# Output-norm steps carried across stage borders, one norm buffer, delta sums on GpSimd, and a new beginning of the delta stage

## The edit

1. Preparation and beginning of the delta stage. The projection weights are loaded before the small constants. ScalarE reads the loaded weights directly and scales them, and VectorE forms the low part from them in one instruction, without the scaled float32 copy. The input norm of sequence 0, with its transposes and cuts, is done inside the preparation block. The input norm of sequence 1 moves in between the convolutions of sequence 0. In the four chunks of sequence 0 the turned values and keys go to two other PSUM banks, and the differences of the next chunk no longer wait for VectorE's scaled keys.
2. Trips of the delta stage. The sum with the residual moves from VectorE to GpSimd, and the four applications of the input norm are spread over chunks 1 to 3.
3. Stage borders. The last output norm of the ternary stage and of the rope stage stops behind its statistics. GpSimd takes the root, and VectorE normalises and adds in the first trip of the next stage. The three later stages share one buffer for their outputs.

```diff
             def _(sp):
                 load_x(sp, 0, x_in, x_loaded)
+                sp.dma_start(a_log[:, :], a["A_log"].partition_broadcast(P)).then_inc(a_in, 16)
+                for k in range(KC):
+                    sp.dma_start(stage[:, k, :], w_v[k]).then_inc(w_in[k], 16)
                 for dst, src in small:
                     sp.dma_start(dst, src).then_inc(consts_in, 16)
-                for k in range(KC):
-                    sp.dma_start(stage[:, k, :], w_v[k]).then_inc(w_in[k], 16)
...
             def _(act):
-                act.wait_ge(consts_in, 16 * len(small))
+                ln.hi_cut.open(act)
+                act.wait_ge(a_in, 16)
                 act.activation(neg_a[:, :], a_log[:, :], ACT.Exp).then_inc(a_ready, 1)
                 for k in range(KC):
-                    act.wait_ge(wf_ready, k + 1)
-                    act.activation(w_hi[:, k, :], wf[:, k, :], ACT.Copy).then_inc(hi_ready, 1)
+                    act.wait_ge(w_in[k], 16)
+                    act.activation(w_hi[:, k, :], stage[:, k, :], ACT.Copy, scale=WS).then_inc(hi_ready, 1)
+                    if k == 0:
+                        ln.cut_hi(act, 0)
...
             def _(dve):
-                for k in range(KC):
-                    dve.wait_ge(w_in[k], 16)
-                    dve.tensor_scalar(wf[:, k, :], stage[:, k, :], WS, None, ALU.mult).then_inc(wf_ready, 1)
...
+                dve.wait_ge(x_loaded, 16)
+                ln.normalise(dve, 0)
...
                 for k in range(KC):
                     dve.wait_ge(hi_ready, k + 1)
-                    dve.tensor_tensor(w_lo[:, k, :], wf[:, k, :], w_hi[:, k, :], ALU.subtract).then_inc(lo_ready, 1)
+                    dve.scalar_tensor_tensor(out=w_lo[:, k, :], in0=stage[:, k, :], scalar=WS, in1=w_hi[:, k, :], op0=ALU.mult,
+                                             op1=ALU.subtract).then_inc(lo_ready, 1)
+                    if k == 0:
+                        ln.cut_lo(dve, 0)
...
-            def differences(i, c):
+            def differences(i, c, apart=False):
                 wait(pe, ev["rg_ready"], i, c + 1)
-                if c >= 1:
+                if c >= 1 and apart:
+                    wait(pe, ev["e_ready"], i, 2 * c)
+                elif c >= 1:
                     wait(pe, ev["vn_ready"], i, c)
                     wait(pe, ev["kd_ready"], i, c)
...
                 for c in range(TT):
-                    differences(0, c)
+                    differences(0, c, apart=True)
                     first_products(0, c, 0)
                     last_products(0, c, 0)
-                    turn_values(0, c, 0)
+                    if c == 0:
+                        wait(pe, ev["ex_ready"], 0)
+                    else:
+                        wait(pe, ev["vn_ready"], 0, c)
+                        wait(pe, ev["kd_ready"], 0, c)
+                    turn_values(0, c, 0, (re_ps, qs_ps))
...
+            def post_add(i):
+                pool.wait_ge(res_loaded, 16 * (i + 1) if isinstance(i, int) else i[0] * 16 + 16 * (i[1] + 1))
+                for t in range(TT):
+                    wait(pool, post.y_read, i, t + 1)
+                    pool.tensor_tensor(x_res[:, t, :], x_res[:, t, :], post.tmp[:, t, :], ALU.add).then_inc(post.x_done.sem, 1)
...
                 for c in range(TT):
                     if not last and c + 1 < TT:
                         decay_rows(nxt, c + 1)
+                    if not first and c == 0:
+                        post_add(prv)
                     squares(i, c)
...
-                front(0)
-                normalise(0)
-                ln.cut_lo(dve, 0)
                 for n in range(NPJ):
                     convolve(0, n, RING[n % 3])
+                    if seqs > 1 and n == 4:
+                        front(1)
+                    if seqs > 1 and n == 6:
+                        normalise(1)
...
-                if seqs > 1:
-                    front(1)
-                    normalise(1)
...
-                    if not first and c == 0:
-                        post_add(prv)
-                    if ahead and c == 1:
-                        normalise(at(i, 2))
+                    if ahead:
+                        for t in ((), (0, 1), (2,), (3,))[c]:
+                            if t == 0 and not first:
+                                wait(dve, post.x_done, prv)
+                            ln.apply(dve, at(i, 2), t)
...
+    def second_half(self, dve, i):
+        return self.steps(dve, i, [self.tmp[:, t, :] for t in range(TT)], None)[TT + 1:]
...
-                    for step in post_steps(i):
+                    for step in post_steps(i)[:TT + 1]:
                         step()
...
+            carried.rstd(pool, seqs - 1)
...
-                behind = [] if first else post_steps(i - 1)
+                behind = carried.second_half(dve, seqs - 1) if first else post_steps(i - 1)
```

More of the change, by code:

```diff
@@ L244, in __init__ @@
     def __init__(self, s, x_sb, half, under_root=1, tmp=None, x_at=None):
+        self.s = s
         self.x_at = x_at or (lambda i, t: x_tile(x_sb, i, t))
@@ L368, in delta_attention @@
         nroot = s.sb("nroot", [P, TT * GH], F32)
+        B = [s.ps(f"b{k}") for k in range(6)]
+        qs_ps, re_ps = s.ps("qs"), s.ps("recur")
+        ln = LayerNormFront(s, None, ident, half, banks=[re_ps, B[0], B[1], B[2]], x_at=lambda i, t: x_in[:, t, :])
         with ExitStack() as prep:
             z = Scope(nc, prep, "dq")
-            stage, wf = z.sb("stage", [P, KC, NW], F32), z.sb("wf", [P, KC, NW], F32)
+            stage = z.sb("stage", [P, KC, NW], F32)
             stage_o, wf_o = z.sb("stage_o", [P, GC, D], F32), z.sb("wf_o", [P, GC, D], F32)
@@ L382, in delta_attention @@
                      (pick[:, :, :, :].rearrange("p j e f -> p (j e f)"), a["delta_pick"]), (cols[:, :], a["delta_cols"]),
-                     (a_log[:, :], a["A_log"].partition_broadcast(P)), (dt_bias[:, :], a["dt_bias"].partition_broadcast(P))]
+                     (dt_bias[:, :], a["dt_bias"].partition_broadcast(P))]
             block = prep.enter_context(nc.Block())
@@ L404, in _ @@
                     pool.memset(head_of[e * GD:(e + 1) * GD, e:e + 1], 1.0).then_inc(made, 1)
+                pool.wait_ge(made, 5)
+                ln.rstd(pool, 0)
+            @block.tensor
+            def _(pe):
+                ln.turned.open(pe)
+                ln.transposes(pe, 0)
             @block.scalar
             def _(act):
-                act.wait_ge(consts_in, 16 * len(small))
+                ln.hi_cut.open(act)
+                act.wait_ge(a_in, 16)
                 act.activation(neg_a[:, :], a_log[:, :], ACT.Exp).then_inc(a_ready, 1)
                 for k in range(KC):
-                    act.wait_ge(wf_ready, k + 1)
-                    act.activation(w_hi[:, k, :], wf[:, k, :], ACT.Copy).then_inc(hi_ready, 1)
-                act.wait_ge(wf_ready, KC + 1)
+                    act.wait_ge(w_in[k], 16)
+                    act.activation(w_hi[:, k, :], stage[:, k, :], ACT.Copy, scale=WS).then_inc(hi_ready, 1)
+                    if k == 0:
+                        ln.cut_hi(act, 0)
+                act.wait_ge(wf_ready, 1)
                 act.activation(wo_hi[:, :, :], wf_o[:, :, :], ACT.Copy).then_inc(hi_ready, 1)
@@ L417, in _ @@
             def _(dve):
-                for k in range(KC):
-                    dve.wait_ge(w_in[k], 16)
-                    dve.tensor_scalar(wf[:, k, :], stage[:, k, :], WS, None, ALU.mult).then_inc(wf_ready, 1)
+                ln.lo_cut.open(dve)
+                dve.wait_ge(x_loaded, 16)
+                ln.normalise(dve, 0)
+                dve.wait_ge(a_ready, 1)
+                dve.tensor_scalar(neg_a[:, :], neg_a[:, :], -1.0, None, ALU.mult).then_inc(lo_ready, 1)
+                for k in range(KC):
+                    dve.wait_ge(hi_ready, k + 1)
+                    dve.scalar_tensor_tensor(out=w_lo[:, k, :], in0=stage[:, k, :], scalar=WS, in1=w_hi[:, k, :], op0=ALU.mult,
+                                             op1=ALU.subtract).then_inc(lo_ready, 1)
+                    if k == 0:
+                        ln.cut_lo(dve, 0)
                 dve.wait_ge(wo_in, 16)
@@ L468, in delta_attention @@
         S, t3 = s.sb("S", [P, GC, GD], F32), s.sb("t3", [P, GC, GD], F32)
-        B = [s.ps(f"b{k}") for k in range(6)]
-        qs_ps, re_ps = s.ps("qs"), s.ps("recur")
-        ln = LayerNormFront(s, None, ident, half, banks=[re_ps, B[0], B[1], B[2]], x_at=lambda i, t: x_in[:, t, :])
         post = LayerNormPost(s, None, half, tmp=ln.xln, x_at=lambda i, t: x_res[:, t, :])
@@ L646, in last_products, with turn_values @@
                 products(i, c, par, range(2, NG))
-            def turn_values(i, c, par):
+            def turn_values(i, c, par, banks=(B[0], B[1])):
                 wait(pe, ev["e_ready"], i, 2 * c + 2)
                 for k in range(GC):
-                    mm = pe.transpose(B[0][:, toks(k)], v[:, k, toks(c)], ident[:, :])
```

(56 more changed lines are left out.)

13 lines of the change are left out of this document (1 added, 12 removed).

## What the kernel has to compute

```python
x = x + layernorm(delta_attention(layernorm(x)))   # 6 heads of 64, conv of 4 taps, gated delta rule
x = x + layernorm(ternary_ffn(layernorm(x)))       # hidden 2048, ternary weights, relu squared
x = x + layernorm(rope_attention(layernorm(x)))    # 16 heads of 32, causal softmax
x = x + layernorm(fp4_ffn(layernorm(x)))           # hidden 1408, weights of 4 bits
```

## Baseline

| what | value |
|---|---|
| median of 3 runs | 3574.03 us (3571.44 to 3580.65) |
| the profiled execution: time, span | 3581.15 us, 3579.3 us |
| PE, VectorE (DVE), ScalarE (ACT), GpSimd (POOL) busy, share of the span | 85%, 69%, 34%, 25% |
| mean granted TensorE clock | 0.914 |
| delta stage, about | 0 to 1300 us |
| ternary stage, about | 1300 to 1917 us |
| rope stage, about | 1917 to 2887 us |
| fp4 stage, about | 2887 to 3579 us |

### Its profile

The page is one execution under the profiler, slowest core; times in us unless marked ns, Lnnn a source line. Parts: engine busy times, 40 slices in busy tenths (PEclk is TensorE's granted clock), DMA queues, the critical chain, the costliest instruction groups (busy, mean ns, idle before and its releaser), DMA issues. The chain is left out here.

```text
span 3579.3 us, 71842 instructions
## 1 busy us (share of the span) xinstructions
PE 3039.2 (85%) x27904; PEld 1699.8 (47%) x27904; DVE 2468.0 (69%) x4655; ACT 1231.2 (34%) x2278; POOL 890.5 (25%) x694
## 2 busy tenths in 40 slices
PE   4799999999998835999997888888888758999997
PEld 2577667677676722444443444444444313333332
DVE  4554755657556248888787667666766668899887
ACT  3133232342332124333332343334333424333343
POOL 0111311112113013777774111111111012111111
PEclk9799898999899557999999999999999879999999
DMA  2000100101000024000000000000000031000000
GB/s 88 13 13 3 37 25 15 37 2 37 25 2 25 25 82 165 1 0 0 0 0 22 1 2 2 2 2 1 2 2 1 1 82 33 12 12 23 12 12 24
DMA packets 37858, 75.38 MB, mean 21 GB/s; under 512 B 3896, under 2 KB 5944, under 8 KB 37560
## 3 DMA queue, kind: packets, MB, share of 16 engines
q1 hardware_dynamic: 37560, 71.20, 5.9%
HBM read 54.41 MB, written 16.78 MB: 20 GB/s over the span
## 5 line engine op out<-in xcount | busy, mean ns | idle before, releaser
L2543 PE MATMUL fp_part<-io_xT_hi,fp_w_gu 128*128 128x512 f16 x704 | 274.6, 390 | 75.0 <-ACT fp_g_acc L2586 38.6
L2544 PE MATMUL fp_part<-io_xT_lo,fp_w_gu 128*128 128x512 f16 x704 | 272.4, 387 | 0.0
L2129 ACT ACTIVATE ra_prob<-ra_t 128x512 f32<-128x512 f32 (+3 forms) x512 | 196.7, 438 | 164.8 <-PE ra_t L2008 160.9
L2239 DVE TENSOR_REDUCE ra_mx<-ra_s 128x1 f32<-128x128 f32 x448 | 194.1, 475 | 82.8 <-PE ra_s L1983 79.2
L1190 DVE SCALAR_TENSOR_TENSOR da_acc<-da_b,da_taps,da_acc 128x511 f32<-128x511 f32 (+2 forms) x216 | 160.3, 744 | 118.5 <-ACT da_acc L909 112.8
L2649 DVE SCALAR_TENSOR_TENSOR fp_g_acc<-fp_part,fp_gu_scl,fp_g_acc 128x512 f32<-128x512 f32 x264 | 195.6, 741 | 54.5 <-ACT fp_g_acc L2586 37.3
L2629 POOL TENSOR_TENSOR fp_h_lo<-fp_h,fp_h_hi 128x512 f16<-128x512 f32 x88 | 101.9, 1158 | 521.2 <-ACT fp_h_hi L2605 521.2
L1629 PE MATMUL tf_y<-tf_w,tf_h_hi 128*128 128x512 bf16 x512 | 195.5, 382 | 32.8 <-DVE tf_h_lo L1752 32.6
L1650 PE MATMUL tf_z<-io_xT_hi,tf_w 128*128 128x512 f16 x512 | 195.2, 381 | 9.9 <-PEq L1487 9.9
L1705 POOL TENSOR_TENSOR tf_sq<-tf_h 128x512 f32<-128x512 f32 x120 | 178.6, 1488 | 85.8 <-DVE tf_h L1747 84.6
L2649 DVE SCALAR_TENSOR_TENSOR fp_u_acc<-fp_part,fp_gu_scl,fp_u_acc 128x512 f32<-128x512 f32 x264 | 195.2, 739 | 0.0
(11 more groups left out here) (373 smaller groups left out, 8063.7 us busy)
## 6 DMA issues: line engine op xcount, KB each, us to landing
fp_words<-fp_words SPq DMA_DIRECT2D x33, 256.0 KB
da_x_in<-x SPq DMA_DIRECT2D x8, 1024.0 KB, 5.6
da_x_res<-x SPq DMA_DIRECT2D x8, 1024.0 KB, 5.5
mixed<-da_x_res SPq DMA_DIRECT2D x8, 1024.0 KB, 4.3
io_x<-mixed SPq DMA_DIRECT2D x8, 1024.0 KB, 13.3
out<-io_x SPq DMA_DIRECT2D x8, 1024.0 KB, 4.3
tq_stage<-W_fc_T SPq DMA_DIRECT2D x16, 256.0 KB, 5.2
tq_stage<-W_proj_T SPq DMA_DIRECT2D x16, 256.0 KB, 2.7
```

The lines of the kernel that those rows point to most:

```text
L2129: act.activation(wedge(j, e, k), t_ps[step(j, k, e) % RING][:, k * P:T], ACT.Exp, scale=SCORE_SCALE).then_inc(ev["exp_done"].sem, 1)
L2239: dve.reduce_max(mx[:, j % 2, t, e:e + 1], banks[e][:, 0:(t + 1) * P], AX).then_inc(ev["mx_ready"].sem, 1)
L2543: pe.matmul(out[:, :], codes, ln.hi[:, k, :], start=True, stop=False)
L2544: pe.matmul(out[:, :], codes, ln.lo[:, k, :], start=False, stop=True).then_inc(ev["part_ready"].sem, 1)
```

## Timing with the edit

Faster: a run takes 1.5% less time than it did.

| | before | after |
|---|---|---|
| median of 4 runs each | 3577.34 us (3571.44 to 3583.96) | 3525.64 us (3515.77 to 3532.75) |
| ratio, 95% interval | | 0.9853 (0.9819 to 0.9887) |
| profiled execution: time, span | 3581.15 us, 3579.3 us | 3520.64 us, 3518.8 us |
| mean granted TensorE clock | 0.914 | 0.925 |

The medians differ by 51.7 us, the two profiled executions by 60.5 us. The traces show where the 60.5 us lie; the medians are the better measure of what the change is worth, as one execution is one draw: the four runs of the changed kernel alone span 17 us. The main cause is the new beginning of the delta stage, which accounts for 36.8 of the 60.5 us.

The account below looks back on a forecast made before the run. The prediction took three places to be bound by chains of small steps, not TensorE's throughput. Beginning 31 us, trips 14 us and borders 3.5 us summed to 48.5 us less, so 3525 us, range 3506 to 3546 us.

Parts of the forecast that it names:

- The norm and the weights in the preparation: Beginning of the delta stage: preparation ends at about 29 us with the first projection just behind it, 15 us less.
- The norm of sequence 1 between the convolutions: Beginning: moving it frees GpSimd's root and saves TensorE's 9.35 us wait, less about 3 us in the convolutions: 6 us.
- The chunks of sequence 0: Beginning: chunks follow at 10.1 us, 3.6 of it TensorE's wait for scaled keys; without it three steps save 10 us.
- The sums moved to GpSimd: Delta trips, chunk 0: sums hold VectorE 3.46 us while TensorE waits; moving them nets 2 us a trip, 14 us.
- the spread norm: Delta trips: the input norm spread over chunks 1 to 3, its effect put near zero.
- The borders: Two stage borders: about 5.5 us leaves with root and scaling, VectorE redoes work next trip; 3 to 4 us for both.
- The strongest way to the other side: Chunk 0: GpSimd's sums slow VectorE, TensorE's clock stays low, 8 us in seven trips; beginning gains nothing: about 3627 us.

## Afterwards

### Why the prediction was right in its time, and where its terms were off

The forecast was 3525 us with a range of 3506 to 3546 us; measured were 3525.64 us. Its sum was 31 us for the beginning of the delta stage, 14 us for its trips and 3.5 us for the stage borders, 48.5 us in all, against a difference of the medians of 51.7 us. The main cause of the outcome is the new beginning of the delta stage: with that part alone put back the kernel took 3565.08 us, 39.4 us more than the changed kernel (32 us by the ratios to the kernel before, taken beside each). With both edits of the trips put back it took 3539.68 us, 14.0 us more, and with the borders put back 3530.46 us, 4.8 us more. The three add up to 58.2 us, somewhat over the 51.7 us, as medians of runs that spread by 7 to 30 us may. That the forecast came within 1 us is luck: the two profiled executions differ by 60.5 us, the four runs of the changed kernel span 17 us, and two terms were off.

**The norm and the weights in the preparation, 15 us.** The step said that the first projection would start just behind a preparation that ends at 29 us. It started at 29.54 us, 15.2 us earlier. Right.

**The norm of sequence 1 between the convolutions, 6 us.** The step said that GpSimd's root would no longer be held back, less 3 us in the convolutions. The lead grew by 7.3 us up to the first differences, and TensorE's wait for the decay rows fell from 9.35 to 0.20 us. Right.

**The chunks of sequence 0, 10 us.** The step said that only TensorE's wait of 3.6 us would leave each of three steps from one chunk to the next. This term was mis-sized: the four differences that begin the chunks took 30.5 us from first to last before and 15.6 us after, 14.9 us less. The wait did not vanish, a wait of 1.0 us for VectorE is left. But the wait had another price with it. A group of differences took 3.4 us at the lower clock and 1.8 us at the full one, and a group of twelve products 1.57 us for 2.4: once TensorE kept busy, its clock was at the full level from the second chunk on.

**The sums moved to GpSimd, 14 us, and the spread norm, near zero.** In each trip a sequence is worked through in chunks 0 to 3, and TensorE begins each chunk only when VectorE has formed its right side. The step said that the sums hold VectorE while TensorE waits, and that moving them would give 2 us a trip net. That mechanism was there. Before, TensorE waited 2.45 us ahead of chunk 1 and worked through that chunk at a mean granted clock of 0.66, 15.08 us in trip 1. With the sums on GpSimd that wait is 0.2 us at most in the trips 1 to 6 of each of the five kernels that have them there, and in trip 1 the chunk took 11.43 us with the norm still in one piece and 10.51 us with it spread. In the three kernels with the sums on VectorE, 14 of the same 18 trips have the wait of 2.45 us. The number held too (14.0 us by the run with both edits undone), but two of its terms did not.

First, the sums on GpSimd were to slow VectorE by a third to a half of 3.46 us, that is by 1.2 to 1.7 us. In trip 1 they slowed two operations on the way to the right side of chunk 0 by 2.1 us together and one behind it by 1.1 us. TensorE's wait there grew from 1.33 to 3.46 us, its clock fell, and chunk 0 took 14.74 us for 12.12. With the sums back on VectorE and the norm left spread, the same operations were short again, chunk 0 took 12.37 us, and the wait of 2.45 us with the low clock stood ahead of chunk 1: the kernel took 3529.37 us, only 3.7 us more than the changed one. So most of what the sums gave in chunk 1 they took in chunk 0.

Second, the spread norm was put near zero. Its net is small, but by luck, as it is two large terms of opposite sign. In one piece the norm holds VectorE for 3 us in chunk 1, behind which TensorE waited 2.2 us ahead of chunk 2 and fell to the lower clock in chunk 2; spreading it, with the sums already on GpSimd, took 16.6 us from the chunks (334.2 to 317.6 us in the traces, where kernels with the same trips differ by 9). But the fourth tile of the norm in chunk 3 then held all transposes of the next trip, and the gaps from the last output of a trip to the next clearing of the state grew from 106 to 123 us, 3.4 us in most trips. With the norm back in one piece the kernel took 3528.52 us, 2.9 us more than the changed one. With the fourth tile in chunk 2 the gaps were back at 107 us and the kernel took 3506.72 us, 18.9 us less than the changed one.

The two edits were added as if independent. Whether they are is open: undone one at a time they cost 3.7 and 2.9 us, undone together 14.0 us, but the 7.4 us between lie inside what the spread of the runs allows. What is shown is that the low clock goes with TensorE's waits and not with the residual's transfers: a chunk with a DMA share of 0.31 had a clock of 0.94, and one with a share of 0.01 a clock of 0.63. Why the clock falls behind one wait and not behind another is open: it fell behind one of 1.32 us in trip 0 of the changed kernel, and stayed at 1.00 behind one of 2.40 us at 1078.75 us of the same trace. No run here tries it.

The Trainium skill, "TensorE: Matmul & The Clock Gate", section "What's actually happening", says that the throttled level is TensorE's default state and that activity releases it. The rows of the trips agree: the granted clock fell to 0.50, the level of 1.2 GHz, behind TensorE's waits, and came back to 1.00 while it worked.

**The borders, 3 to 4 us.** The step said that about 5.5 us would leave each border and most of it come back in the next first trip, where VectorE is busy too. By the traces 5.4 and 4.4 us left, and 2.9 and 2.0 us came back, 4.9 us net. Right, a little low.

The strongest way to the other side, a clock held low in each chunk 0 at 8 us a trip, began to happen: in trip 1 chunk 0 had a clock of 0.65 for 1.00 before, and chunk 0 was 0.3 to 2.6 us longer in five of the trips 1 to 6. It cost no more, and chunks 1 and 2 got the full clock back.

### What to carry to other kernels

Where VectorE feeds a recurrent chain on TensorE, a stall costs more than its own length: it may drop TensorE's clock for the next chunk, so look at the clock by window before and behind each stall, and measure two repairs of the same chain together as well as one at a time. Work moved to GpSimd is not free beside VectorE's operations on two SBUF tensors (1.65 us for 0.56); a place where VectorE reads PSUM or idles looks better, which was not tried here. Before a small operation is put at the end of a stretch, ask who waits for the last of its kind: one tile of 0.54 us delayed sixteen transposes and cost 3.4 us a trip.

### What the runs showed of the hardware that was not expected

GpSimd's sum of two SBUF tensors delayed VectorE's operations even where these were tiny: a `tensor_scalar` on 24 elements a partition took 1.19 us for 0.18, and 0.18 us again with the sums back on VectorE.

The granted clock and the pace of the matmuls can disagree for a while. From 29.5 to 32.3 us of the changed kernel the windows give a clock of 1.00:

```profile
29.50:32.30 2.80, 2.76 (x9) 1.33 (x10) 1.53 (x2) 1.28 (x1) 0.00 (x0) 1.00 0.52 122
32.30:36.00 3.70, 3.70 (x23) 2.09 (x21) 0.00 (x0) 1.12 (x4) 0.00 (x0) 1.00 1.03 393
```

but the projections in the first of them started 0.33 us apart and took 0.54 us each, while from 33 us on they started 0.17 us apart and took 0.33 us. TensorE had been idle for 11.74 us before. So the time of a single matmul is to be read beside the clock.

GpSimd's power on 24 elements a partition took 4.16 us, and its power on 4 elements 1.01 us. In the beginning of the delta stage the first stood ahead of the decay rows on GpSimd, so its late start was a wait of TensorE.
